# Two graph layers on one core: four more source tiles in slots, one gathered tile fewer, and picked rows weighed by ScalarE alone

## The chip, the cores and the metric

The kernel runs on one core of a Trainium2 chip. The metric is the device time of one execution in microseconds. Three runs of the kernel before took 2555.05, 2556.9 and 2561.38 us, median 2556.9. Five engines work beside each other and wait for each other through semaphores: TensorE (PE; its weight loads are PEld), VectorE (DVE), ScalarE (ACT), GpSimd (POOL), and SyncE (SP), which here only issues transfers.

## The reference

6,250 nodes with 128 features, 106,250 edges sorted by destination, four edge types and an edge weight. First a GCN of three layers and a log-softmax, then a weighted relational network of two layers:

```python
def _gcn_conv(x, src, dst, norm, W, b, num_nodes):
    h = x @ W
    msg = h[src] * norm[:, None]
    out = jax.ops.segment_sum(msg, dst, num_segments=num_nodes)
    return out + b

def _rgcn_conv(x, src, dst, edge_type, edge_weight, W, root, bias):
    xj = x[src]
    m = jnp.zeros((xj.shape[0], W.shape[2]), dtype=x.dtype)
    for r in range(W.shape[0]):
        mask = (edge_type == r).astype(x.dtype)[:, None]
        m = m + mask * (xj @ W[r])
    m = m * edge_weight[:, None]
    out = jax.ops.segment_sum(m, dst, num_segments=x.shape[0])
    return out + x @ root + bias
...
x = _layernorm(x + _L0_gnn_ref(...), axis=-1)
x = _layernorm(x + _L1_gnn_ref(...), axis=-1)
```

The second network is the part that the change is about: every destination node sums, over its incoming edges, the weighted rows of the sources, each through the matrix of its edge's type.

## The kernel before

**The GCN.** The nodes are 49 tiles of 128. A dense, blocked adjacency matrix (14 blocks of 448 columns) is built during the first GCN layer and read back from DRAM for the second and third. Beside the products of the second layer VectorE ranks the edges for the later network: for each of 64 parts, `find_buckets` makes a one-hot of the edge's source tile, BUCKETS x 13 columns wide, and sums it along the row (a scan); `keep_ranks` adds what TensorE summed over the partitions, masks it and reduces it to one rank for each edge. Five parts are done beside each block but the first two (none and four), and the block's last 14 products wait for the fifth. Beside the third layer the edges are moved into their slots (`move_edges`).

**The two aggregations** (d = 0 and 1). The sorted edges are 64 parts of 13 x 128, and each part's destinations lie in a window of 112 nodes. For a part, the edges whose source lies in the first BUCKETS = 32 node tiles get a slot each, up to CAP = 32 for a tile, so 1,024 slots in BT = 8 tiles. All other edges go to OT = 6 gathered tiles, whose rows are already multiplied by their type's matrix and lie in a table in DRAM (`rel_table`). A part passes through these functions:

- SP, `load_part`: the slots' list (256 KB) and a record with keys, weights and indices.
- DVE: `make_picks` (L1125) one-hot of the list; `make_keys` (L1133) one-hots of type and destination, one for each slot tile; `make_hots` (L1149) weighted one-hots for the gathered tiles.
- PE, `pick` (L1660): products of 32 x 128 that pick source rows into PSUM, two halves (high and low float16 parts) for each bucket, eight slot tiles in the two banks of `pa`.
- ACT, `keep_picks` (L749 through `activation`): each picked tile times its weight to float16, the high part. DVE, `keep_low` (L1140): the same product again from PSUM, less the high part, to float16.
- PE, `key_sums` (L1673): the kept rows times the key one-hots, sums for each type and destination in `pc`. ACT, `keep_sums`: moves them to SBUF.
- POOL, `gather_parts` (L679): OT indirect transfers of 128 rows, four parts deep.
- PE, `close_window` (L1683, L1688): gathered rows times their one-hots, then the sums times the types' matrices; DVE, `add_window` (L1157) adds the window to the result.

The order on each engine is written out. PE takes, in turn, the picks of part i, the key sums of part i-1 and the window of part i-2 (`summed_parts`); DVE goes through `part_step`, ACT through `act_parts`. Each waits by counts of semaphores. `picks_kept`, the lists and the one-hots have two buffers, the records and gathered rows four.

**The ends of the aggregations.** EARLY = 6 of the 7 node chunks are finished before the last parts are, since no edge of the last six parts goes there. Work on these chunks stands between the last parts: after the first aggregation ReLU (`relu_sums`) and the rows of the second table (`second_rows`, L1758; `rel_rows_out`), after the second the transposes (`turn_sums`), `last_norm` and the output. If the edges don't fit their slots and gathered tiles, a flag sends both aggregations to a dense sweep instead.

Of the kernel before, what the change touches and what calls it, by code (L numbers as in the profile page):

```python
# [33 lines left out]
P = 128  # L34
# [36 lines left out]
BUCKETS = 32  # L71
CAP = 32
BT = BUCKETS * CAP // P
OT = 6
# [6 lines left out]
DEPTH = 4  # L81
BUILT_FIRST = 4
# [55 lines left out]
class Parts:  # L138


    def __init__(self, sem, landed):
# [5 lines left out]
        self.picked = sem("part_picked")  # L147
        self.high_made = sem("part_high_made")
# [40 lines left out]
def build(nc, x, src, dst, slots, first_dst, edge_type, weight, gcn_w, gcn_b, rel_w1, rel_w2,  # L189
# [9 lines left out]
    with ctx:  # L199
# [106 lines left out]
        def in_kept(at, words):  # L306
# [13 lines left out]
        over16 = in_bucket.rearrange("p s n -> p (s n)")  # L320
        over_so_far = so_far.rearrange("p s n -> p (s n)")
        slot_f = in_kept(at + TILES // 2 + 5 * half_hot, TILES)
        assert at + TILES // 2 + 5 * half_hot + TILES <= kept_at[0] - TILES
# [12 lines left out]
        list_rows = in_kept(0, PARTS * BT // 2).bitcast(F16)\  # L336
            .rearrange("p (q n) -> p q n", n=P)
# [9 lines left out]
        recs = dis[:, at:at + DEPTH * REC].rearrange("p (q n) -> p q n", q=DEPTH)  # L347
        assert at + DEPTH * REC <= NODES
        g16_all = g16[:, :, :, :].rearrange("p a t f -> p (a t f)")
        x_parts = g16_all[:, 0:2 * BUCKETS * F].rearrange("p (a t f) -> p a t f", a=2, t=BUCKETS)  # L350
        picks_kept = g16_all[:, 2 * BUCKETS * F:2 * BUCKETS * F + 4 * BT * F]\
            .rearrange("p (s a t f) -> p s a t f", s=2, a=2, t=BT)
        spare = big[:, ACC + 2 * NODES:ACC + 2 * NODES + 2 * BT * P].bitcast(F16)
# [172 lines left out]
        def _(sp):  # L526
# [65 lines left out]
            for d in range(REL_LAYERS):  # L592
# [10 lines left out]
                with sp.If(sparse_slow == 0):  # L603
                    if d == 0:
                        sp.wait_ge(lists_stored, 16 * (PARTS * BT // P))
# [131 lines left out]
        def _(act):  # L737
            act.sem_inc(pair_kept, 2)
            act.sem_inc(stage_kept, 2)
            act.sem_inc(hops.sums_kept, 2)  # L740
            act.sem_inc(b_free, 1)
# [137 lines left out]
            with act.If(sparse_slow == 0):  # L879
                act.wait_ge(once_summed, LISTS_TURNED)  # L880
                activation(list_rows, pc[:, 0, :].rearrange("p (q n) -> p q n", n=P), ACT.Copy)\
                    .then_inc(lists_kept, 1)
                act.wait_ge(lists_kept, 1)
                for q in range(PARTS * BT // P):
                    act.dma_start(list_dram[q * P:(q + 1) * P, :], list_rows[:, q, :]).then_inc(lists_stored, 16)
# [49 lines left out]

            def keep_picks(d, at):
# [30 lines left out]
            def late_rows(i):  # L967
                if LATE + 4 <= i:
                    rel_rows_out(i - LATE - 4, 1)

            with act.If(sparse_slow == 0):
                act_parts(0, late_rows)
                for c in range(PARTS + 1 - LATE - 4, EARLY):
# [27 lines left out]
            def late_norm(i):  # L1001
                if LATE + 3 <= i:
                    last_norm(i - LATE - 3)

            with act.If(sparse_slow == 0):
                act_parts(1, late_norm)
                for c in range(PARTS + 1 - LATE - 3, EARLY):
# [9 lines left out]
        def _(v):  # L1017
# [13 lines left out]
            v.sem_inc(hops.low_made, 2)  # L1031
# [89 lines left out]
            def make_picks(d, at):  # L1121

                v.wait_ge(hops.list_landed[at.s], at.uses(2, 16, 16 * (PARTS // 2 * d + 1)))
                v.wait_ge(hops.picked, at.count(2, 2 * PARTS * d + 2))
# [944 lines left out]
```

## Time and profile before

| | |
|---|---|
| profiled execution, device time | 2560.65 us |
| its span, first to last instruction | 2558.9 us |
| median of the runs | 2556.9 us |
| PE busy | 2216.8 us (87%) |
| DVE busy | 2091.9 us (82%) |
| ACT busy | 875.9 us (34%) |
| POOL busy | 863.9 us (34%) |
| the two aggregations, from the first key sums of each to those of the last undisturbed part | 1481.53 to 1937.55 us, 2035.49 to 2478.07 us |
| granted TensorE clock, mean | 0.957 |

A share of the whole span says little here, as the stages have different limits. The trace is read by stage, and in a stage by what the engine that others wait for does itself. Busy time of PE and PEld overlaps; a duration of an instruction holds a fixed part that overlaps with the next one, so costs are taken from start to start where rows allow it.

### The profile page before, as it was taken

What the parts mean: (1) busy time and instruction counts of PE and PEld (TensorE: products, weight loads), DVE (VectorE), ACT (ScalarE), POOL (GpSimd) and SP (SyncE); (2) the same over time, 40 slices, a digit from 0 to 9 for tenths busy, and PEclk for the clock granted to TensorE, in tenths of its full rate; (3) what the DMA queues carried; (4) which work ended last, traced back from release to release, by engine and by line L of the source; (5) the groups of instructions that cost most, each with busy time, mean ns of one, the idle gap of its engine ahead of it and who ended that gap; (6) DMA issues with size and microseconds to landing.
All of it is one profiled execution on the core that took longest, in us unless ns stands there. A gap on an engine that the chain in (4) does not pass through costs nothing.

```text
span 2558.9 us, 64137 instructions
## 1 busy us (share of the span) xinstructions
PE 2216.8 (87%) x21067; PEld 1477.9 (58%) x21067; DVE 2091.9 (82%) x6045; ACT 875.9 (34%) x1955; POOL 863.9 (34%) x892
## 2 busy tenths in 40 slices
PE   8984899999999997799994898888889898888883
PEld 8973566666654445444552366666655376665662
DVE  5558999999778888788888598888885498888886
ACT  0021777777410001000003643333334443333333
POOL 0022011111100000000002077777775377777771
PEclk9996799999999998899997999999999999999996
DMA  3000344444599885677842533333334433333332
GB/s 86 0 27 0 143 188 197 176 176 176 213 342 289 287 287 166 208 243 246 253 135 69 202 97 88 89 92 88 91 91 142 152 97 93 87 90 91 87 86 65
DMA packets 128413, 366.85 MB, mean 143 GB/s; under 512 B 48258, under 2 KB 56172, under 8 KB 126540
## 3 DMA queue, kind: packets, MB, share of 16 engines
q1 hardware_dynamic: 93340, 311.55, 35.8%
q0 software_dynamic: 25200, 52.09, 8.2%
q10 hardware_dynamic: 9792, 2.17, 0.4%
q8 instruction: 46, 0.75, 0.1%
q14 instruction: 35, 0.29, 0.0%
HBM read 255.99 MB, written 109.73 MB: 143 GB/s over the span
## 4 chain that ended last, share of the span: by engine, by line
POOL 24%; issue 23%; DVE 22%; PE 17%; DVEq 2%; ACT 2%; DMA 1%; POOLq 0%; ACTq 0%; SPq 0%
POOL kept L679 24%; DVE kept L1317 8%; PE pa L1887 5%; PE pw L1758 2%; PE pb L1758 2%; PE pc L1673 2%; DVE kept L1312 1%; PE pa L1827 1%; DVE kept L1435 1%; DVE kept L1377 1%; DVE kept L1441 1%; DVE kept L1389 1%; DVEq L1317 1%; DVE kept L1393 1%; PE pb L1683 1%
## 5 line engine op out<-in xcount | busy, mean ns | idle before, releaser
L679 POOL DMA_INDIRECT kept<-rel_table,dis x768 | 750.0, 977 | 370.5 <-issue 231.7
L1887 PE MATMUL pa<-big,g 128*128 128x448 f16 x2744 | 541.1, 355 | 4.8 <-issue 4.8
L1673 PE MATMUL pc<-dis,g 128*128 128x448 f16 x2048 | 417.1, 358 | 6.2 <-DVE g L1140 6.2
L749 ACT ACTIVATE g<-pa,dis 128x128 f16<-128x128 f32 x1024 | 278.8, 382 | 418.2 <-PE pa L1660 398.7
L1887 PEld LDWEIGHTS pa<-big,g 128*128 128x128 f16 x2744 | 263.1, 99 | 240.0 <-issue 11.7
L1140 DVE SCALAR_TENSOR_TENSOR g<-pa,dis,g 128x128 f16<-128x128 f32 x1024 | 286.7, 341 | 45.0 <-ACT g L749 44.3
L1317 DVE TENSOR_SCALAR kept<-iota,kept 128x196 f16<-128x196 f16 x1568 | 317.7, 274 | 0.0
L1827 PE MATMUL pa<-big,g 128*128 128x448 f16 x1372 | 315.8, 353 | 0.8 <-POOL big L702 0.8
L1673 PEld LDWEIGHTS pc<-dis,g 128*128 128x128 f16 x2048 | 192.1, 99 | 189.2 <-issue 9.4
L1133 DVE TENSOR_SCALAR dis<-iota,dis 128x448 f16<-128x448 f16 x1024 | 294.1, 347 | 0.3 <-PE pc L1673 0.3
L1683 PE MATMUL pb<-dis,kept 128*128 128x112 f32 x1536 | 199.0, 279 | 108.9 <-DMA kept<-rel_table,dis 107.5
L1683 PEld LDWEIGHTS pb<-dis,kept 128*128 128x128 f32 x1536 | 183.0, 191 | 155.2 <-issue 119.3
L749 ACT ACTIVATE big<-pw 128x784 f32 (+2 forms) x245 | 190.8, 779 | 89.2 <-PE pw L1844 41.3
L749 ACT ACTIVATE big<-pb 128x784 f32 (+2 forms) x245 | 190.6, 778 | 62.5 <-PE pb L1844 46.8
L1149 DVE TENSOR_SCALAR dis<-iota,dis 128x112 f32<-128x112 f32 x768 | 201.5, 352 | 0.0
L1827 PEld LDWEIGHTS pa<-big,g 128*128 128x128 f16 x1372 | 130.0, 97 | 65.8 <-POOL big L702 1.2
L749 ACT ACTIVATE hT<-hT,bg (+1 forms) x42 | 28.0, 666 | 374.5 <-DVE hT L1307 374.5
L1646 PE MATMUL pb<-big 128*98 128x64 f16 x832 | 152.8, 363 | 3.6 <-DVE big L1059 3.6
L702 POOL TENSOR_TENSOR big<-big,ident 128x128 f16 (+3 forms) x56 | 26.5, 502 | 383.0 <-ACT big L749 383.0
L690 POOL TENSOR_TENSOR hT<-hT,dis (+1 forms) x28 | 39.5, 1410 | 342.8 <-ACT hT L749 342.8
L1646 PEld LDWEIGHTS pb<-big 128*98 128x98 f16 x832 | 152.6, 280 | 3.7 <-DVE big L1059 3.7
L1660 PE MATMUL pa<-g,big 128*32 128x128 f16 x8192 | 140.6, 221 | 15.5 <-DVE g L1140 11.4
(265 smaller groups left out, 2606.5 us busy)
## 6 DMA issues: line engine op xcount, KB each, us to landing
big<-a_dram SPq DMA_DIRECT2D x196, 784.0 KB, 4.2
a_dram<-big SPq DMA_DIRECT2D x14, 5488.0 KB, 15.2
big<-list_dram SPq DMA_DIRECT2D x128, 256.0 KB, 3.3
rel_table<-big SPq DMA_DIRECT2D x98, 256.0 KB, 2.1
kept<-rel_table,dis POOLq DMA_INDIRECT x768
dis<-rec_dram SPq DMA_DIRECT2D x128, 31.0 KB
out<-big SPq DMA_DIRECT2D x6, 448.0 KB
rec_dram<-kept ACTq DMA_DIRECT2D x64, 31.0 KB, 2.9
```

Source lines behind the costliest of these rows:

```text
L679: pool.indirect_dma_start(out=part_rows[:, at.q * OT + t, :], out_offset=None, in_=rel_tables[d], in_offset=bass.IndirectOffsetOnAxis(ap=r ...
L749: return act.activation(out_, in_, func, **kw)
L1133: hot = v.tensor_scalar(keys_hot[:, at.s, t, :], iota16[:, :], recs[:, at.q, ST + t:ST + t + 1], None, ALU.is_equal)
L1140: low = v.scalar_tensor_tensor(picks_kept[:, at.s, 1, t, :], pa[:, u, (t % 4) * P:(t % 4 + 1) * P], recs[:, at.q, 3 * ST + t:3 * ST + t + ...
L1149: hot = v.tensor_scalar(whots[:, at.s, t, :], iota[:, 0:WIN], recs[:, at.q, 2 * ST + n:2 * ST + n + 1], recs[:, at.q, 3 * ST + n:3 * ST + ...
L1317: hot = v.tensor_scalar(key_hot[t][:, r * 2 + h, :], iota16[:, 0:DKEYS], key_t[:, bass.ds(w0 * 2 + (r * 2 + h), 1)], None, ALU.is_equal)
L1646: mm = pe.matmul(pb[0:HI, 0, 0:LO], hi_hot[:, s, :, k], lo_hot[:, s, :, k], start=False, stop=False, skip_group_check=True)
L1660: mm = pe.matmul(pa[a * CAP:(a + 1) * CAP, u, t * P:(t + 1) * P], picks[:, at.s, g * CAP:(g + 1) * CAP], x_parts[:, half, g, :], start=(ha ...
L1673: mm = pe.matmul(pc[:, at.s, 0:KEYS], picks_kept[:, at.s, half, t, :], keys_hot[:, at.s, t, :], start=(t == 0 and half == 0), stop=(t == B ...
L1683: mm = pe.matmul(pb[:, at.s, 0:WIN], part_rows[:, at.q * OT + t, :], whots[:, at.s, t, :], start=(t == 0), stop=False)
L1827: mm = pe.matmul(pa[:, s, 0:GB], g16[:, part, hi, :], a_blocks[:, s, hi, :], start=(part == 0 and hi == 0), stop=(part == 1 and hi == NODE ...
L1887: mm = pe.matmul(pa[:, s, 0:GB], g16[:, half, h, :], a_blocks[:, s, h, :], start=(h == 0 and half == 0), stop=(h == NODE_TILES - 1 and hal ...
```

## The change

BUCKETS goes from 32 to 36, OT from 6 to 5. So BT goes from 8 to 9 slot tiles, and ST = BT + OT stays 14. The ninth tile of picked rows goes to a bank of `pw`, so the picks have three banks (BANKED: tiles 0 to 3, 4 to 7, and 8). The picked rows are weighed once, by ScalarE, into a float32 tile `weighed` in SBUF (`weigh`); ScalarE rounds that to the high part (`keep_high`), and VectorE subtracts the two for the low part (`keep_low`). A bank is free for the next part's picks when `weigh` has read it, and no longer only after `keep_low`. As `pw` is now used by picks until the last part, and `picks_kept` lies in the last three chunks of `hT`, the early chunks' work moves behind the parts: it begins at step 64 of the loops in place of step 61 or 62.

```diff
-BUCKETS = 32
+BUCKETS = 36
 CAP = 32
 BT = BUCKETS * CAP // P
-OT = 6
+OT = 5
+
+BANKED = [range(t, min(t + 4, BT)) for t in range(0, BT, 4)]
+BANKS = len(BANKED)
...
+        weighed = g16_all[:, at:at + 2 * BT * F].bitcast(F32).rearrange("p (t f) -> p t f", f=F)
+
+        at = (CHUNKS - 3) * CN
+        picks_kept = hT[:, at:at + 2 * BT * F].bitcast(F16).rearrange("p (s a t f) -> p s a t f", s=2, a=2, t=BT)
...
+            def weigh(d, at, u):
+
+                act.wait_ge(hops.picked, at.count(BANKS, BANKS * (PARTS * d + 2) + u + 1))
+                act.wait_ge(hops.low_made, at.count(BANKS, BANKS * PARTS * d + u + 1))
+                for t in BANKED[u]:
+                    a = activation(weighed[:, t, :], bank_of_picks(u)[:, (t % 4) * P:(t % 4 + 1) * P], ACT.Copy,
+                                   scale=recs[:, at.q, 3 * ST + t:3 * ST + t + 1])
+                a.then_inc(hops.weighed, 1)
+
+            def keep_high(d, at, u):
+                tiles = slice(BANKED[u][0], BANKED[u][-1] + 1)
+                act.wait_ge(hops.weighed, at.count(BANKS, BANKS * (PARTS * d + 1) + u + 1))
+                activation(picks_kept[:, at.s, 0, tiles, :], weighed[:, tiles, :], ACT.Copy).then_inc(hops.high_made, 1)
+
             def keep_picks(d, at):
 
                 act.wait_ge(hops.rec_landed[at.q], at.uses(DEPTH, 16, 16 * (PARTS // DEPTH * d + 1)))
                 act.wait_ge(hops.keyed, at.count(1, PARTS * d + 1))
-                for u in range(2):
-                    act.wait_ge(hops.picked, at.count(2, 2 * PARTS * d + u + 5))
-                    for t in range(u * 4, u * 4 + 4):
-                        a = activation(picks_kept[:, at.s, 0, t, :], pa[:, u, (t % 4) * P:(t % 4 + 1) * P], ACT.Copy,
-                                       scale=recs[:, at.q, 3 * ST + t:3 * ST + t + 1])
-                    a.then_inc(hops.high_made, 1)
+                for u in range(BANKS + 1):
+                    if u < BANKS:
+                        weigh(d, at, u)
+                    if u > 0:
+                        keep_high(d, at, u - 1)
...
             def late_rows(i):
-                if LATE + 4 <= i:
-                    rel_rows_out(i - LATE - 4, 1)
+                if i >= PARTS:
+                    rel_rows_out(i - PARTS, 1)
...
             def keep_low(d, at, u):
-                v.wait_ge(hops.high_made, at.count(2, 2 * PARTS * d + u + 1))
-                for t in range(u * 4, u * 4 + 4):
-                    low = v.scalar_tensor_tensor(picks_kept[:, at.s, 1, t, :], pa[:, u, (t % 4) * P:(t % 4 + 1) * P],
-                                                 recs[:, at.q, 3 * ST + t:3 * ST + t + 1], picks_kept[:, at.s, 0, t, :],
-                                                 op0=ALU.mult, op1=ALU.subtract)
-                low.then_inc(hops.low_made, 1)
+                tiles = slice(BANKED[u][0], BANKED[u][-1] + 1)
+                v.wait_ge(hops.high_made, at.count(BANKS, BANKS * PARTS * d + u + 1))
+                v.tensor_tensor(picks_kept[:, at.s, 1, tiles, :], weighed[:, tiles, :], picks_kept[:, at.s, 0, tiles, :],
+                                ALU.subtract).then_inc(hops.low_made, 1)
...
                 pe.wait_ge(hops.picks_made, at.count(1, PARTS * d + 3))
-                for u in range(2):
-                    pe.wait_ge(hops.low_made, at.count(2, 2 * PARTS * d + u + 1))
-                    for t in range(4):
+                for u in range(BANKS):
+                    pe.wait_ge(hops.weighed, at.count(BANKS, BANKS * PARTS * d + u + 1))
+                    bank = pa[:, u, :] if u < 2 else pw[:, 0, :]
+                    for t in BANKED[u]:
```

`make_keys`, `make_picks`, `make_hots`, `gather_parts`, `find_buckets` and `keep_ranks` keep their text and follow BT, OT and BUCKETS.

ScalarE, one part inside the loop of `act_parts`; `pa` and `pw` are the banks of picks, `dis` (before) and `big` (now) hold the records, `g` held `picks_kept` and holds `weighed` now, `hT` holds `picks_kept` now. Before:

```order
L749 ACTIVATE g<-pa,dis 128x128 x4
L941 REGISTER_ALU
L749 ACTIVATE g<-pa,dis 128x128 x4
L948 REGISTER_ALU
L749 ACTIVATE dis<-pc,tiny 128x448
```

And now:

```order
L759 ACTIVATE g<-pa,big 128x128 x4
L957 REGISTER_ALU
L759 ACTIVATE g<-pa,big 128x128 x4
L759 ACTIVATE hT<-g 128x512
L957 REGISTER_ALU
L759 ACTIVATE g<-pw,big 128x128
L759 ACTIVATE hT<-g 128x512
L759 ACTIVATE hT<-g 128x128
L980 REGISTER_ALU
L759 ACTIVATE dis<-pc,tiny 128x448
```

Nine weighing instructions stand where eight stood, and three roundings of a bank each are new, so the first rounding comes after the second bank's weighing.

VectorE, one part inside the loop of `aggregate_parts`, from the picks of the next part to the one-hots of the gathered tiles. Before:

```order
L1125 TENSOR_SCALAR big<-big,own_p 128x1024
L1157 ISA
L1157 TENSOR_TENSOR big<-big,pb 128x112
L1133 TENSOR_SCALAR dis<-iota,dis 128x448 x4
L1140 SCALAR_TENSOR_TENSOR g<-pa,dis,g 128x128 x4
L1133 TENSOR_SCALAR dis<-iota,dis 128x448 x4
L1140 SCALAR_TENSOR_TENSOR g<-pa,dis,g 128x128 x4
L1149 TENSOR_SCALAR dis<-iota,dis 128x112 x6
```

And now:

```order
L1157 TENSOR_SCALAR big<-big,own_p 128x1152
L1187 ISA
L1187 TENSOR_TENSOR big<-big,pb 128x112
L1165 TENSOR_SCALAR dis<-iota,big 128x448 x4
L1172 TENSOR_TENSOR hT<-g,hT 128x512
L1165 TENSOR_SCALAR dis<-iota,big 128x448 x5
L1172 TENSOR_TENSOR hT<-g,hT 128x512
L1172 TENSOR_TENSOR hT<-g,hT 128x128
L1179 TENSOR_SCALAR dis<-iota,big 128x112 x5
```

Eight products from PSUM became three subtractions in SBUF, there is one key one-hot more and one gathered one-hot fewer.

TensorE, the last parts of the first aggregation (the rows with `wr,hT` are those of the second table). Before:

```order
L1683 MATMUL pb<-dis,kept 128x112 x6
L1688 MATMUL pb<-dis,wr 128x112 x4
L1758 MATMUL pw<-wr,hT 128x512 x7
L1660 MATMUL pa<-g,big 32x128 x64
L1673 MATMUL pc<-dis,g 128x448 x16
L1683 MATMUL pb<-dis,kept 128x112 x6
L1688 MATMUL pb<-dis,wr 128x112 x4
L1758 MATMUL pw<-wr,hT 128x512 x7
```

And now:

```order
L1694 MATMUL pa<-g,big 32x128 x64
L1694 MATMUL pw<-g,big 32x128 x8
L1707 MATMUL pc<-dis,hT 128x448 x18
L1717 MATMUL pb<-dis,kept 128x112 x5
L1722 MATMUL pb<-dis,wr 128x112 x4
L1707 MATMUL pc<-dis,hT 128x448 x18
L1717 MATMUL pb<-dis,kept 128x112 x5
L1722 MATMUL pb<-dis,wr 128x112 x4
L1792 MATMUL pw<-wr,hT 128x512 x7
```

The first rows of the second table now come after the last picks and the last key sums; a part has 72 picks, 18 key products and 5 gathered products where it had 64, 16 and 6.

## Rows read from the trace of the kernel before

**Rows 1.** Busy time by stage: stretch, length, engines, clock, DMA share, GB/s.

```profile
699.00:1007.00 308.00, 286.49 (x1581) 155.75 (x1579) 263.14 (x381) 18.68 (x25) 21.19 (x15) 0.97 0.88 291
...
1470.00:1942.00 472.00, 409.39 (x6232) 290.04 (x6231) 408.56 (x1502) 176.58 (x566) 359.14 (x368) 0.99 0.35 90
```

**Rows 2.** Timeline, PE, an early part of the second aggregation: start, length.

```profile
2072.89 1.08 PE L1660 MATMUL pa<-g,big 128*32 128x128 f16 x64
...
2073.90 3.20 PE L1673 MATMUL pc<-dis,g 128*128 128x448 f16 x16
...
2076.93 1.49 PE L1683 MATMUL pb<-dis,kept 128*128 128x112 f32 x12
...
2078.26 1.06 PE L1688 MATMUL pb<-dis,wr 128*128 128x112 f32 x8
...
2079.24 0.96 PE L1660 MATMUL pa<-g,big 128*32 128x128 f16 x56
```

**Rows 3.** Timeline, a later part: POOL's first transfers of two parts, PE's wait.

```profile
1702.29 0.94 POOL L679 DMA_INDIRECT kept<-rel_table,dis  x1 [0.31 <-issue]
...
1709.94 0.94 POOL L679 DMA_INDIRECT kept<-rel_table,dis  x1 [0.30 <-issue]
...
1711.66 1.56 PE L1683 MATMUL pb<-dis,kept 128*128 128x112 f32 x12 [0.97 <-DMA kept<-rel_table,dis]
```

**Rows 4.** Timeline, key sums of parts 0 and 61, then 0 and 60.

```profile
1481.53 2.78 PE L1673 MATMUL pc<-dis,g 128*128 128x448 f16 x7
...
1937.55 3.20 PE L1673 MATMUL pc<-dis,g 128*128 128x448 f16 x16
...
2035.49 2.05 PE L1673 MATMUL pc<-dis,g 128*128 128x448 f16 x5
...
2478.07 3.20 PE L1673 MATMUL pc<-dis,g 128*128 128x448 f16 x16
```

**Rows 5.** Timeline, DVE and ACT, the part of rows 2.

```profile
2071.84 1.56 DVE L1149 TENSOR_SCALAR dis<-iota,dis 128x112 f32<-128x112 f32 x6
...
2073.68 2.18 ACT L749 ACTIVATE g<-pa,dis 128x128 f16<-128x128 f32 x8 [2.18 <-PE pa L1660]
...
2073.91 1.06 DVE L1133 TENSOR_SCALAR dis<-iota,dis 128x448 f16<-128x448 f16 x4
...
2074.89 1.11 DVE L1140 SCALAR_TENSOR_TENSOR g<-pa,dis,g 128x128 f16<-128x128 f32 x4
```

**Rows 6.** ACT groups by line and shape: count, busy us, mean ns, idle before.

```profile
L749 ACT ACTIVATE g<-pa,dis 128x128 f16<-128x128 f32 x1024 | 278.8, 382 | 418.2 <-PE pa L1660 398.7 <-issue 19.2 <-ACT big L749 0.2
...
L934 ACT ACTIVATE g<-big,tiny 128x512 f16<-128x512 f32 x1 | 0.7, 722 | 0.2 <-ACT big L749 0.2
```

**Rows 7.** The chain that ended last, two blocks of the second GCN layer.

```profile
794.23 2.67 PE pa L1887 x14
...
813.80 2.67 PE pa L1887 x14
```

**Rows 8.** Timeline, DVE, one ranking step in such a block.

```profile
801.42 0.58 DVE L1377 TENSOR_TENSOR kept<-iota,kept 128x416 f16<-128x416 f16 x1
802.03 1.02 DVE L1382 TENSOR_TENSOR_SCAN kept<-kept 128x416 f16<-128x416 f16 x1
...
804.91 0.58 DVE L1377 TENSOR_TENSOR kept<-iota,kept 128x416 f16<-128x416 f16 x1
```

**Rows 9.** Timeline, DVE, a scan of twice the width.

```profile
1021.41 1.89 DVE L1405 TENSOR_TENSOR_SCAN kept<-kept 128x832 f16<-128x832 f16 x1
```

**Rows 10.** Timeline, PE, rows of the second table back to back.

```profile
1985.96 6.92 PE L1758 MATMUL pw<-wr,hT 128*128 128x512 f32 x14 [0.91 <-ACTq L896]
...
1993.78 6.91 PE L1758 MATMUL pw<-wr,hT 128*128 128x512 f32 x14 [0.91 <-ACTq L896]
```

**Rows 11.** Timeline, DVE, first instructions of two last norms.

```profile
2530.03 1.08 DVE L1597 TENSOR_TENSOR big<-pw,big 128x896 f32<-128x896 f32 x1
...
2537.25 1.08 DVE L1597 TENSOR_TENSOR big<-pw,big 128x896 f32<-128x896 f32 x1
```

More of the change, by code:

```diff
@@ L81 @@
 DEPTH = 4
+LIST_TILES = -(-PARTS * BT // P)
 BUILT_FIRST = 4
@@ L147, in __init__ @@
         self.picked = sem("part_picked")
+        self.weighed = sem("part_weighed")
         self.high_made = sem("part_high_made")
@@ L346, in build @@
         at += 2 * KEYS
[L347 to L348 removed]
+        assert at <= NODES
         g16_all = g16[:, :, :, :].rearrange("p a t f -> p (a t f)")
         x_parts = g16_all[:, 0:2 * BUCKETS * F].rearrange("p (a t f) -> p a t f", a=2, t=BUCKETS)
[L351 to L353 removed]
+        at = 2 * BUCKETS * F
+        weighed = g16_all[:, at:at + 2 * BT * F].bitcast(F32).rearrange("p (t f) -> p t f", f=F)
+        at = (CHUNKS - 3) * CN
+        picks_kept = hT[:, at:at + 2 * BT * F].bitcast(F16).rearrange("p (s a t f) -> p s a t f", s=2, a=2, t=BT)
+        at = ACC + 2 * NODES + 2 * BT * P
+        recs = big[:, at:at + DEPTH * REC].rearrange("p (q n) -> p q n", q=DEPTH)
+        assert at + DEPTH * REC <= NODE_TILES * GB
+        spare = big[:, ACC + 2 * NODES:at].bitcast(F16)
         picks = spare[:, 0:2 * BT * P].rearrange("p (s n) -> p s n", s=2)
@@ L740, in _ @@
             act.sem_inc(hops.sums_kept, 2)
+            act.sem_inc(hops.weighed, BANKS)
             act.sem_inc(b_free, 1)
@@ L880, in _ @@
                 act.wait_ge(once_summed, LISTS_TURNED)
[L881 to L885, printed above, removed]
+                for b, first in enumerate(range(0, LIST_TILES, 4)):
+                    tiles = range(first, min(first + 4, LIST_TILES))
+                    n = min(P, PARTS * BT - tiles[-1] * P)
+                    if n < P and len(tiles) > 1:
+                        raise ValueError("a last tile of lists with fewer rows has a bank of its own")
+                    activation(list_rows[0:n, first:tiles[-1] + 1, :],
+                               pc[0:n, b, 0:len(tiles) * P].rearrange("p (q n) -> p q n", n=P), ACT.Copy)\
+                        .then_inc(lists_kept, 1)
+                    act.wait_ge(lists_kept, b + 1)
+                    for q in tiles:
+                        act.dma_start(list_dram[q * P:q * P + n, :], list_rows[0:n, q, :]).then_inc(lists_stored, 16)
             def rel_rows_out(c, d, beside=None):
@@ L967, in late_rows @@
             def late_rows(i):
-                if LATE + 4 <= i:
-                    rel_rows_out(i - LATE - 4, 1)
+                if i >= PARTS:
+                    rel_rows_out(i - PARTS, 1)
             with act.If(sparse_slow == 0):
                 act_parts(0, late_rows)
-                for c in range(PARTS + 1 - LATE - 4, EARLY):
+                for c in range(1, EARLY):
                     rel_rows_out(c, 1)
@@ L1001, in late_norm @@
             def late_norm(i):
-                if LATE + 3 <= i:
-                    last_norm(i - LATE - 3)
+                if i >= PARTS:
+                    last_norm(i - PARTS)
             with act.If(sparse_slow == 0):
                 act_parts(1, late_norm)
-                for c in range(PARTS + 1 - LATE - 3, EARLY):
+                for c in range(1, EARLY):
                     last_norm(c)
@@ L1172, in part_step @@
                     make_keys(d, at, range(BT // 2, BT))
-                    keep_low(d, at, 1)
+                    for u in range(1, BANKS):
+                        keep_low(d, at, u)
                 if 1 <= i <= PARTS or not whole:
@@ L1193, in aggregate_parts @@
                     single(i)
-                    if i >= LATE + 3:
+                    if i >= PARTS:
                         v.wait_ge(hops.window_added, LATE + PARTS * d + 2)
-                        early(i - LATE - 3)
+                        early(i - PARTS)
+                for c in range(3, EARLY):
+                    early(c)
                 v.wait_ge(hops.window_added, PARTS * (d + 1) + 2)
@@ L1943, in _ @@
             pe.wait_ge(h3_ready, 1)
-            for q in range(PARTS * BT // P):
-                mm = pe.matmul(pc[:, 0, q * P:(q + 1) * P], slot_lists[:, q * P:(q + 1) * P], ident16[:, :],
+            for q in range(LIST_TILES):
+                n = min(P, PARTS * BT - q * P)
+                mm = pe.matmul(pc[0:n, q // 4, (q % 4) * P:(q % 4 + 1) * P], slot_lists[:, q * P:q * P + n], ident16[:, :],
                                start=True, stop=True)
@@ L1996, in _ @@
                 summed_parts(0, late_rows)
-                for c in range(PARTS + 2 - LATE - 4, EARLY):
+                for c in range(2, EARLY):
                     second_rows(c)
@@ L2013, in _ @@
                 summed_parts(1, late_sums)
-                for c in range(PARTS + 2 - LATE - 3, EARLY):
+                for c in range(2, EARLY):
                     turn_sums(c)
```

39 lines of the change are left out of this document (20 added, 19 removed).

## The prediction, made blind

> **What bounds the kernel now.** I read the busy times by stage first. The reader is to see that the two aggregations are almost a thousand microseconds of the span, that in the first PE and DVE are busy for 409 of 472 us each and POOL for 359, and that the second GCN layer has PE busy for 286 of 308 us and DVE for 263 [rows 1]. Shares so alike don't name the limit, so next came the timeline inside an aggregation, at two places.
>
> Early in an aggregation PE never waits. The four phases of a part start 1.01, 3.03, 1.33 and 0.98 us apart, and the next part's picks 6.35 us after this one's [rows 2]. Later POOL sets the pace: its first transfers for two parts start 7.65 us apart, 1.275 us for each of six, and PE waits 0.97 us for gathered rows [rows 3]. The four-deep buffers let PE run ahead for a dozen parts, then they are used up. From the key sums of part 0 to those of part 61 it is 456.0 us, from part 0 to part 60 of the second aggregation 442.6 us, 898.6 us for 121 parts, 7.43 us each [rows 4]. So a part costs 7.65 us for most of the way and could cost 6.35 us if POOL were faster.
>
> In the second GCN layer the chain of waits goes through the ranking: the last 14 products of two blocks start 19.57 us apart [rows 7], and between them DVE goes through five ranking steps of 3.49 us [rows 8]. The 98 products of a block need about 18.5 us of PE at the pace of rows 2 (3.03 us for 16), so DVE's steps, not PE, set the block.
>
> **The change part by part.**
>
> *POOL.* Five transfers in place of six: 5 x 1.275 = 6.38 us a part.
>
> *PE.* Picks 72 for 64: 1.01 to 1.14 us. Key products 18 for 16: 3.03 to 3.41. Gathered products 10 passes for 12: 1.33 to 1.11. The types' products stay at 0.98. The sum is 6.64 us [rows 2]. That is above POOL's 6.38, so PE becomes the bound. The picks now wait for `weighed` rather than for `keep_low`, which comes earlier; worth nothing where PE has no wait, and rows 2 have none.
>
> *DVE.* Per part it loses eight products (2 x 1.11 us) and a sixth of the gathered one-hots (1.56 to 1.30), and gains one key one-hot (0.27) [rows 5]. The three subtractions have no row of their kind. Bounds: no less than one of the old products each, 3 x 0.28 = 0.8, and no more than 2 x 1.11, since they touch 9 tiles in 3 instructions where 8 instructions touched 8. I take 1.6. DVE loses about 0.6 us a part and stays below PE, which it also did before in the early parts. Price: nothing, hidden beside PE; if DVE were the bound, it would be a gain.
>
> *ACT.* Nine weighings: 0.27 us each at the pace of rows 5 (8 in 2.18), 0.38 each by the lone duration [rows 6]. Three roundings: 0.72 for a bank by the nearest row, from SBUF, float32 to float16, 512 wide, and 0.38 for the single tile [rows 6]. With the copy of the sums (at most 0.72) a part takes 2.43 + 1.82 + 0.72 = 5.0 us if they follow each other closely, 6.0 if every one takes its lone duration. Both are under 6.64. I take 5.0, since rows 5 are the same shape on the same engine. What must be on time is the low part: from the start of the picks ACT begins 0.79 us later [rows 2, 5]; two banks weighed 2.2, rounding 0.7, third bank 0.3, roundings 0.7 and 0.4, then a hand-over and the last subtraction, some 0.8: 5.9 us. PE asks for it at 6.64 + 1.14 = 7.8 us. The slack is 1.9 us.
>
> The Trainium skill says on "ScalarE: Activation LUTs", section "Rules for kernel authors", that products belong on VectorE rather than ScalarE. The trace does not bear that out for this shape: 0.27 us a tile on ACT and 0.28 on DVE [rows 5]. By that rule the weighing would be dearer on ScalarE than what VectorE is spared; the first rival below prices such a ScalarE.
>
> *Sum of the aggregations.* 121 x 6.64 = 803.4 us for 898.6: **-95.2 us**.
>
> *Ranking.* BUCKETS x 13 goes from 416 to 468 columns, an eighth more. Twice the columns take a scan from 1.02 to 1.89 us [rows 8, 9], so about 0.15 us of an instruction is fixed. A step has five instructions: 3.49 - 0.75 = 2.74 us that grow by an eighth, 0.34 us. Bounds: 0.30 if the reduction grows by one column a cycle, 0.44 if all of 3.49 us grows. In a block four whole steps and the first two instructions of the fifth (0.16) lie before the last 14 products, 1.53 us; the rest of the fifth lies beside them. Eleven blocks follow each other so, and the last has five whole steps before the scale of the next layer, 1.9 us: **+18.7 us** (16 to 24). Nothing hides this, since DVE sets the block; if PE's 18.5 us were really 19.57, it would still all be added. Moving the edges beside the third layer keeps ST = 14 and its cost.
>
> *Ends of the aggregations.* After the first one the six late rows of the table now lie behind the parts. Counted from the key sums of part 61: before, the last of these rows end near 71 us. Now: 5.5 (rest of that step) + 6.6 + 5.5 + 6.9 (first rows) + 2.1 (last window) + 5 x 7.8 + 6.9, as rows back to back start 7.8 us apart [rows 10]: 72.5, **+1.5 us**. After the second, norms are 7.2 us apart [rows 11] and sit behind each other: from the key sums of part 60, 24.3 us to the last key sums and window, 1.1 to the first norm, five norms of 7.2 to the sixth, then 21.7 to the end as before: 83 for 80.8 us, **+2.2 us**. Before, norms and parts took turns on DVE, so little is lost by putting them behind each other.
>
> *Small.* A sixth chunk of kept node rows (36 tiles for 32), about 0.4 more for ACT and 0.8 for DVE in each aggregation; half a microsecond at each start for the longer hand-over; a fifth list tile: **+3.7 us** together.
>
> -95.2 + 18.7 + 1.5 + 2.2 + 3.7 = -69.1 us. The profiled execution took 2560.65 us itself, so 2491.6 us; it lies 3.75 us above the median of the runs, and I forecast that median: **2488 us**. A part could cost 7.2 us (898.6 - 26.1 over 121) before the gain is gone.
>
> **The rivals.**
>
> 1. *ScalarE becomes the bound: slower.* Lone durations give 6.0 us a part; six waits, each costing a full hand-over of 0.25 us (half of the picks' 1.08 us past their start is 2073.43, ACT starts at 2073.68 [rows 2, 5]), add 1.5: 7.5 us, 104 us more than forecast, 2592 us. It decides from 7.2 us a part. Against it: eight weighings in 2.18 us, and four of the six waits are for work long done. Chance 0.08.
>
> 2. *POOL stays the bound.* Its margin is only 0.26 us. If two of the five transfers are held for the length of a key one-hot (0.27), a part takes 6.92 us and the kernel 2522 us. Rows 3 speak against it: six transfers are evenly 1.275 us, with DVE full of such one-hots. The Trainium skill ("SBUF — State Buffer", "Who interferes with whom") says that a VectorE instruction in a two-port mode locks GpSimd out of writing descriptors for its whole length; this rival is what that rule would make of more one-hots. Chance 0.08.
>
> 3. *PE waits for the low part.* The chain of 5.9 us would have to grow by 2.5 us for a part of 7.2 us; then 2556 us, no change. For it: ACT's and DVE's waits are now in turns; against it: 1.9 us of slack. Chance 0.05.
>
> 4. *It falls back.* The slots and gathered tiles might not hold the edges, and the dense sweep would run. Counted over the reference's edge list, the fullest part leaves 633 edges for 640 places, so it should not. Chance 0.01, far slower.
>
> **How the numbers follow.** The forecast has 0.78. Its own range is 2476 to 2500 us (a part of 6.55 to 6.7 us, the ranking's 16 to 24, the ends 4 us either way). With the second rival the range for 8 in 10 is 2474 to 2524. About 0.3% is what a measurement of this kernel can tell from no change. Faster: forecast and second rival and part of the third, 0.87. Same: most of the third, 0.04. Slower: the first, the fourth, 0.09.
>
> **What would show it.** Phases of a part on PE 6.6 us apart from the first part to the last, without waits for gathered rows. POOL's transfers with idle time for the records or used rows between parts. DVE waiting on ACT for about a microsecond a part. Blocks of the second GCN layer 21.1 us apart. Last norms 7.2 us apart behind the last part. I am wrong if PE's key sums wait for `keep_low`, if PE's transfer wait is still there, or if the blocks don't stretch.

## The result and the profile after

The changed kernel takes 2484.8 us (median of 4 runs, 2483.4 to 2487.56). The kernel before took 2558.74 us in the same comparison, so the ratio is 0.9713, with a 95% interval of 0.9697 to 0.9730. The forecast of 2488 us was a ratio of 0.9731. The spans of the profiled executions, 2485.5 and 2558.9 us, differ by 73.4 us; the forecast's sum was 69.1.

The first look goes to the key sums of the same parts as in [rows 4]. PE's timeline of the changed kernel; the columns are start, length, engine, line, operation:

```profile
1500.69 6.31 PE L1707 MATMUL pc<-dis,hT 128*128 128x448 f16 x18 [2.22 <-DVE hT L1172]
...
1906.20 3.01 PE L1707 MATMUL pc<-dis,hT 128*128 128x448 f16 x15
...
2008.53 4.81 PE L1707 MATMUL pc<-dis,hT 128*128 128x448 f16 x17 [2.38 <-DVE hT L1172]
...
2405.35 2.82 PE L1707 MATMUL pc<-dis,hT 128*128 128x448 f16 x14
```

From part 0 to part 61 it is now 405.5 us (456.0 before), from part 64 to part 124 396.8 us (442.6). The three stretches between these starts and the two ends of the span account for all of the difference: 19.2 us more up to the first key sums, 50.5 and 45.8 us less in the aggregations, 4.4 us more between them and 0.7 us less at the end.

Next one part of the second aggregation, from the picks of one part to those of the next, which answers to [rows 2, 5] and, for POOL, to [rows 3]:

```profile
2238.64 1.08 PE L1694 MATMUL pa<-g,big 128*32 128x128 f16 x64
2238.68 0.94 POOL L688 DMA_INDIRECT kept<-rel_table,big  x1 [0.30 <-issue]
2239.50 2.17 ACT L759 ACTIVATE g<-pa,big 128x128 f32<-128x128 f32 x8 [2.02 <-PE pa L1694]
2239.55 0.28 PE L1694 MATMUL pw<-g,big 128*32 128x128 f16 x8
2239.70 0.51 DVE L1157 TENSOR_SCALAR big<-big,own_p 128x1152 f16<-128x1152 f16 x1
2239.76 3.58 PE L1707 MATMUL pc<-dis,hT 128*128 128x448 f16 x18
2239.92 1.10 POOL L688 DMA_INDIRECT kept<-rel_table,big  x1 [0.30 <-issue]
...
2241.33 0.94 POOL L688 DMA_INDIRECT kept<-rel_table,big  x1 [0.30 <-issue]
2241.51 0.68 ACT L759 ACTIVATE hT<-g 128x512 f16<-128x512 f32 x1
...
2242.22 0.69 DVE L1172 TENSOR_TENSOR hT<-g,hT 128x512 f16<-128x512 f32 x1 [0.84 <-ACT hT L759]
...
2242.58 1.15 POOL L688 DMA_INDIRECT kept<-rel_table,big  x1 [0.30 <-issue]
...
2243.18 1.26 PE L1717 MATMUL pb<-dis,kept 128*128 128x112 f32 x10
...
2244.03 0.94 POOL L688 DMA_INDIRECT kept<-rel_table,big  x1 [0.30 <-issue]
2244.26 0.88 DVE L1172 TENSOR_TENSOR hT<-g,hT 128x512 f16<-128x512 f32 x2
2244.28 1.06 PE L1722 MATMUL pb<-dis,wr 128*128 128x112 f32 x8
...
2245.27 1.08 PE L1694 MATMUL pa<-g,big 128*32 128x128 f16 x64
2245.28 0.94 POOL L688 DMA_INDIRECT kept<-rel_table,big  x1 [0.30 <-issue]
```

PE's phases are 1.12, 3.42, 1.10 and 0.99 us, 6.63 together, without a wait. VectorE waits 0.84 us for ScalarE's first rounding. But POOL shows something that the forecast didn't have. Its five transfers do not start 1.275 us apart. They start 1.24, 1.41, 1.25, 1.45 and 1.25 us apart, which is 6.60 us: as much as PE. The two long ones started while VectorE was at the one-hot of the list (L1157) and at the first subtraction (L1172).

The busy time in a stretch of 340 us and POOL's group in it (busy time and mean ns of one, then idle time by what ended it):

```profile
2060.00:2400.00 340.00, 340.00 (x5587) 249.30 (x5576) 297.02 (x978) 220.61 (x669) 261.98 (x257) 1.00 0.40 99
```

```profile
L688 POOL DMA_INDIRECT kept<-rel_table,big x257 | 262.2, 1020 | 78.3 <-issue 78.0 <-DMA big<-rec_dram 0.3
```

PE is busy for all 340.00 us. POOL's 262.2 us and the 0.30 us in front of each transfer make 340.5, so POOL never rests either. Still it is PE that a part waits for: PE has no wait, and POOL is some two parts ahead. The products of 2243.18 above use the rows of five transfers, of which this is the last:

```profile
2227.89 0.94 POOL L688 DMA_INDIRECT kept<-rel_table,big  x1 [0.30 <-issue]
```

It ends 14.3 us before them. In the kernel before, where PE waits for gathered rows, the last transfer of a late part ends only 2.0 us before the products that use it. What POOL would need if PE were faster, this profile can't say.

The second GCN layer, answering to [rows 7]: VectorE's scaling of two successive blocks.

```profile
885.71 0.69 DVE L1340 SCALAR_TENSOR_TENSOR hT<-pa,tiny,dis 128x448 f32 x1 [1.00 <-PE pa L1921]
...
906.76 0.68 DVE L1340 SCALAR_TENSOR_TENSOR hT<-pa,tiny,dis 128x448 f32 x1 [0.98 <-PE pa L1921]
```

Blocks are 21.05 us apart (19.57 before). At the end of the kernel, the first instructions of the last norms, as in [rows 11]:

```profile
2430.48 1.09 DVE L1630 TENSOR_TENSOR big<-pw,big 128x896 f32<-128x896 f32 x1 [3.84 <-PE pw L2007]
...
2437.71 1.08 DVE L1630 TENSOR_TENSOR big<-pw,big 128x896 f32<-128x896 f32 x1
...
2451.30 1.04 DVE L1630 TENSOR_TENSOR big<-pw,big 128x896 f32<-128x896 f32 x1
...
2457.59 1.04 DVE L1630 TENSOR_TENSOR big<-pw,big 128x896 f32<-128x896 f32 x1
```

They are 7.23 us apart while the last windows are still added, and 6.3 us behind that.

### The profile page after: what moved, and what is told of

The parts are those of the page before. It is cut to its first block, busy times and chain, and to the rows that moved or that the text cites. A ratio compares the mean times of both kernels' runs of the same rounds, so it can differ in the third digit from the quotient of the medians.

```text
span 2485.5 us, 67120 instructions
## 1 busy us (share of the span) xinstructions
PE 2233.3 (90%) x22096; PEld 1502.2 (60%) x22096; DVE 2027.0 (82%) x5408; ACT 1069.0 (43%) x2470; POOL 776.5 (31%) x764
## 4 chain that ended last, share of the span: by engine, by line
PE 48%; DVE 23%; issue 16%; DVEq 2%; ACT 2%; DMA 0%; POOL 0%; ACTq 0%; SPq 0%; POOLq 0%
PE pc L1707 18%; DVE kept L1350 8%; PE pb L1717 6%; PE pa L1921 5%; PE pa L1694 5%; PE pb L1722 5%; PE pw L1792 2%; PE pb L1792 2%; DVE kept L1410 2%; PE pa L1861 1%; DVE kept L1345 1%; DVE kept L1468 1%; DVE kept L1422 1%; DVE kept L1474 1%; DVEq L1350 1%
## 5 line engine op out<-in xcount | busy, mean ns | idle before, releaser
L688 POOL DMA_INDIRECT kept<-rel_table,big x640 | 660.0, 1031 | 353.2 <-issue 192.0
L1707 PE MATMUL pc<-dis,hT 128*128 128x448 f16 x2304 | 462.1, 355 | 4.6 <-DVE hT L1172 4.6
L759 ACT ACTIVATE g<-pa,big 128x128 f32<-128x128 f32 x1024 | 278.2, 382 | 275.0 <-PE pa L1694 259.6
L1707 PEld LDWEIGHTS pc<-dis,hT 128*128 128x128 f16 x2304 | 216.2, 98 | 207.9 <-issue 5.1
L1165 DVE TENSOR_SCALAR dis<-iota,big 128x448 f16<-128x448 f16 x1152 | 327.4, 348 | 0.4 <-PE pc L1707 0.4
L1172 DVE TENSOR_TENSOR hT<-g,hT 128x512 f16<-128x512 f32 (+1 forms) x384 | 201.4, 550 | 107.5 <-ACT hT L759 107.4
L759 ACT ACTIVATE hT<-g 128x512 f16<-128x512 f32 (+1 forms) x384 | 199.6, 575 | 0.0
L1717 PEld LDWEIGHTS pb<-dis,kept 128*128 128x128 f32 x1280 | 162.9, 192 | 12.0 <-issue 0.5
L1179 DVE TENSOR_SCALAR dis<-iota,big 128x112 f32<-128x112 f32 x640 | 169.2, 355 | 0.0
L1717 PE MATMUL pb<-dis,kept 128*128 128x112 f32 x1280 | 161.8, 273 | 0.0
```

Source lines behind the costliest of these rows:

```text
L688: pool.indirect_dma_start(out=part_rows[:, at.q * OT + t, :], out_offset=None, in_=rel_tables[d], in_offset=bass.IndirectOffsetOnAxis(ap=r ...
L759: return act.activation(out_, in_, func, **kw)
L1165: hot = v.tensor_scalar(keys_hot[:, at.s, t, :], iota16[:, :], recs[:, at.q, ST + t:ST + t + 1], None, ALU.is_equal)
L1172: v.tensor_tensor(picks_kept[:, at.s, 1, tiles, :], weighed[:, tiles, :], picks_kept[:, at.s, 0, tiles, :], ALU.subtract).then_inc(hops.lo ...
L1179: hot = v.tensor_scalar(whots[:, at.s, t, :], iota[:, 0:WIN], recs[:, at.q, 2 * ST + n:2 * ST + n + 1], recs[:, at.q, 3 * ST + n:3 * ST + ...
L1707: mm = pe.matmul(pc[:, at.s, 0:KEYS], picks_kept[:, at.s, half, t, :], keys_hot[:, at.s, t, :], start=(t == 0 and half == 0), stop=(t == B ...
```

## The experiments

The change is an exchange of 4 source tiles for one gathered tile, another way of weighing, a wider ranking, and early chunks moved behind the parts. The first four runs take these apart and ask what sets a part. Two surprises among them led to the next runs.

**The exchange without the new weighing.** ScalarE writes the high part from PSUM and VectorE forms the product again, as before, now for nine tiles in three banks; PE's picks wait for the low part.

```diff
...
-                tiles = slice(BANKED[u][0], BANKED[u][-1] + 1)
+                bank = pa[:, u, :] if u < 2 else pw[:, 0, :]
...
-                v.tensor_tensor(picks_kept[:, at.s, 1, tiles, :], weighed[:, tiles, :], picks_kept[:, at.s, 0, tiles, :],
-                                ALU.subtract).then_inc(hops.low_made, 1)
+                for t in BANKED[u]:
+                    low = v.scalar_tensor_tensor(picks_kept[:, at.s, 1, t, :], bank[:, (t % 4) * P:(t % 4 + 1) * P],
+                                                 recs[:, at.q, 3 * ST + t:3 * ST + t + 1], picks_kept[:, at.s, 0, t, :],
+                                                 op0=ALU.mult, op1=ALU.subtract)
+                low.then_inc(hops.low_made, 1)
...
-                    pe.wait_ge(hops.weighed, at.count(BANKS, BANKS * PARTS * d + u + 1))
+                    pe.wait_ge(hops.low_made, at.count(BANKS, BANKS * PARTS * d + u + 1))
```

> The changed kernel (36 tiles with slots, 5 gathered, three banks of picks), but weighed as before: ScalarE writes the high part straight from PSUM, VectorE forms the same product again from PSUM for the low part, and a bank is free after that. My theory, that TensorE sets the pace of a part and that moving the weighing to ScalarE was worth little by itself: VectorE gives 9 products of 0.28 us for subtractions of 0.69 and 0.88, so 0.95 us more, but no longer waits 0.85 us for the late first rounding; parts stay at 6.62 us, total 2480 to 2492 us. The rival, that the move to ScalarE is what lets TensorE set the pace: VectorE's 5.75 us busy a part becomes 6.7 us, and the picks wait for the low part to free their bank; parts of 6.7 to 7.0 us, total 2495 to 2531 us.

Measured: 2485.2 us, ratio 0.9707 (0.9694 to 0.9720), the same as the changed kernel. Busy time in the same stretch as above:

```profile
2060.00:2400.00 340.00, 340.00 (x5517) 249.39 (x5516) 334.50 (x1281) 156.15 (x510) 256.87 (x256) 1.00 0.39 98
```

PE is again busy for all of it, and VectorE for 334.50 us in place of 297.02. The whole gain comes with the exchange; what the new weighing takes off VectorE is worth nothing here.

**The new weighing without the exchange.**

```diff
-BUCKETS = 36
+BUCKETS = 32
...
-OT = 5
+OT = 6
```

> The changed kernel with 32 tiles with slots and 6 gathered tiles again: the new weighing and the work of the early chunks behind the parts remain. My theory, that six transfers on GpSimd set the pace of the kernel before: parts of 7.4 us on average as before, late parts at 7.65, total 2555 to 2566 us, no gain. The rival, that weighing on ScalarE by itself shortens a part: TensorE's four phases would run at 6.4 to 6.6 us a part, total 2440 to 2465 us (without the wider ranking).

Measured: 2628.85 us, ratio 1.027 (1.0254 to 1.0286). Both theories miss: it is slower than the kernel before by 69 us. POOL's transfers and VectorE's subtractions in one part:

```profile
2299.37 0.94 POOL L688 DMA_INDIRECT kept<-rel_table,big  x1 [0.30 <-issue]
...
2300.35 0.69 DVE L1172 TENSOR_TENSOR hT<-g,hT 128x512 f16<-128x512 f32 x1 [1.93 <-ACT hT L759]
2300.61 1.24 POOL L688 DMA_INDIRECT kept<-rel_table,big  x1 [0.30 <-issue]
...
2302.12 0.68 DVE L1172 TENSOR_TENSOR hT<-g,hT 128x512 f16<-128x512 f32 x1
2302.16 1.45 POOL L688 DMA_INDIRECT kept<-rel_table,big  x1 [0.30 <-issue]
...
2303.92 0.94 POOL L688 DMA_INDIRECT kept<-rel_table,big  x1 [0.30 <-issue]
```

A transfer that starts 0.04 us into a subtraction of 0.68 us takes 1.45 us, one that starts 0.26 us into it 1.24 us, and the others 0.94. Each long one delays all that follow.

**The ranking's width alone, in the kernel before.** The one-hot, scan, sums and reduction get 36 x 13 columns; edges of the four added tiles are still gathered.

```diff
-                                iota16[:, 0:BUCKETS].unsqueeze(2).to_broadcast([P, BUCKETS, PT]),
+                                iota16[:, 0:RANKED].unsqueeze(2).to_broadcast([P, RANKED, PT]),
...
+                then(v.scalar_tensor_tensor(over16, grp16, float(BUCKETS), over16, op0=ALU.is_ge, op1=ALU.max))
```

> The kernel before with one edit: the ranking is 36 x 13 columns wide in place of 32 x 13, and edges of the four added tiles are still gathered (one more instruction in the placing of the edges says so). My theory, that the ranking's width alone lengthens the second GCN layer: blocks 21.06 us apart in place of 19.58, 17.9 us more in all, total 2573 to 2580 us. The rival, that the width is hidden and the layer became longer for another reason: total 2555 to 2562 us.

Measured: 2576.9 us, ratio 1.0062 (1.0047 to 1.0078), 17 us more than before. The last 14 products of two blocks, from the chain that ended last:

```profile
776.64 2.67 PE pa L1889 x14
797.69 2.67 PE pa L1889 x14
```

They are 21.05 us apart, as in the changed kernel. This is the price of the four tiles' ranking, and in this order nothing hides it.

**TensorE relieved.** The low parts' products are left out of the key sums, and what they add is missing from the result.

```diff
-                    for half in range(2):
-                        mm = pe.matmul(pc[:, at.s, 0:KEYS], picks_kept[:, at.s, half, t, :], keys_hot[:, at.s, t, :],
-                                       start=(t == 0 and half == 0), stop=(t == BT - 1 and half == 1))
+                    mm = pe.matmul(pc[:, at.s, 0:KEYS], picks_kept[:, at.s, 0, t, :], keys_hot[:, at.s, t, :],
+                                   start=(t == 0), stop=(t == BT - 1))
```

> The changed kernel without the low parts' products in the key sums (9 products for 18; the low parts are still made, and what they add to the sums is left out). TensorE's part falls from 6.62 by 9 x 0.19 us to 4.9 us. My theory, that TensorE is the bound and GpSimd next, 0.25 us behind: parts of 6.35 to 6.4 us, TensorE waits for gathered rows, GpSimd has no idle time left, total 2452 to 2460 us. Rival one, that GpSimd or the chain through ScalarE and VectorE already holds the part: 6.6 us, total 2480 to 2486 us. Rival two, that GpSimd has more room than its five transfers of 1.275 us say: 5.8 us, set by VectorE's busy time, total 2380 to 2395 us.

Measured: 2483.84 us, ratio 0.9709 (0.9694 to 0.9724). Nine products fewer a part bring nothing; my theory falls and the first rival has the time right. POOL's group and PE's gathered products between 2060 and 2380 us:

```profile
L688 POOL DMA_INDIRECT kept<-rel_table,big x235 | 249.5, 1062 | 71.6 <-issue 70.1 <-DMA big<-rec_dram 1.5
...
L1716 PE MATMUL pb<-dis,kept 128*128 128x112 f32 x470 | 64.6, 286 | 57.6 <-DMA kept<-rel_table,big 57.3
```

PE now waits 57.3 us for gathered rows, and POOL (249.5 + 71.6 = 321.1 of 320 us) sets the pace. That pace is not the one that PE set before: 235 transfers are 47 parts, 6.8 us each. The early parts of each aggregation, while POOL's lead lasts, are 4.6 to 5.9 us apart, and only the mean over an aggregation, 6.62 and 6.60 us, is as before. That the total is the same to a microsecond is therefore chance. What it shows is that the changed kernel has no reserve on POOL, where the forecast had put 0.26 us a part.

**TensorE relieved and no subtractions.** The three subtractions are left out too, and a bare increment stands in their place, so that the low parts are not made at all.

```diff
...
-                v.tensor_tensor(picks_kept[:, at.s, 1, tiles, :], weighed[:, tiles, :], picks_kept[:, at.s, 0, tiles, :],
-                                ALU.subtract).then_inc(hops.low_made, 1)
+                v.sem_inc(hops.low_made, 1)
...
```

> As the run without the low parts' products, and VectorE's three subtractions a part are left out too (a bare increment stands in their place; the low parts are missing from the result). TensorE does the same as in that run, which took 2483.8 us with GpSimd always at work and TensorE waiting for gathered rows. My theory, formed from that run, that a transfer on GpSimd which starts while VectorE subtracts two SBUF tensors is held until the subtraction ends (1.20 us on average in place of 0.94): without them a part takes five transfers of 1.25 us and at most 0.16 more beside the one-hot of the list, 6.3 to 6.45 us, total 2452 to 2466 us. The rival, that GpSimd's 6.6 us a part have another cause (more transfers in flight, the records' place in another buffer): no change, 2480 to 2487 us.

Measured: 2433.47 us, ratio 0.9503 (0.9488 to 0.9517), 50 us less than with the subtractions. POOL's group between 2060 and 2330 us:

```profile
L688 POOL DMA_INDIRECT kept<-rel_table,big x211 | 206.1, 977 | 64.3 <-issue 61.6 <-DMA big<-rec_dram 2.7
```

The mean transfer falls from 1062 to 977 ns, and POOL still never rests (270.4 of 270 us). The cause is as expected and the effect larger than the range: from the key sums of part 0 to those of part 61 a part takes 6.30 us, in the second aggregation 6.20 us, against 6.62 and 6.60 with the subtractions. The expectation counted no part below POOL's pace, but the first few of each aggregation are 5.0 us apart, until the buffers are used up.

**32 and 6 with the low part from PSUM.** ScalarE weighs into SBUF and rounds as in the changed kernel, but VectorE forms the low part as in the diff of the first experiment.

> As the run with 32 tiles with slots, 6 gathered and the new weighing, which took 2628.9 us, but VectorE forms the low part from PSUM again, by one product for each tile, and a bank is free after that; ScalarE still weighs into SBUF and rounds. My theory, that the subtractions of two SBUF tensors hold GpSimd's transfers by 0.5 to 0.6 us a part: back to the pace of the kernel before, 7.65 us a part, total 2553 to 2570 us. The rival, that ScalarE's longer way to the high part makes that kernel slow: still 2615 to 2630 us.

Measured: 2579.89 us, ratio 1.0088 (1.0069 to 1.0108). 49 of the 69 us are gone, so the subtractions were the cause of those. The range was too low by 10 us, however. The key sums of parts 0, 61, 64 and 124 show where the rest lies:

```profile
1480.94 3.36 PE L1710 MATMUL pc<-dis,hT 128*128 128x448 f16 x9
...
1937.23 1.69 PE L1710 MATMUL pc<-dis,hT 128*128 128x448 f16 x8
...
2046.13 4.29 PE L1710 MATMUL pc<-dis,hT 128*128 128x448 f16 x11
...
2487.23 2.07 PE L1710 MATMUL pc<-dis,hT 128*128 128x448 f16 x10
```

The aggregations are back at 456.3 and 441.1 us, as in [rows 4]. But from part 61 to part 64 it is 108.9 us for 97.9, and from part 124 to the end of the span (2576.8) 89.6 for 80.8: 19.7 us. I put that down to the early chunks' work, which no longer lies beside the last parts: the rows of the second table begin 22.8 us behind the key sums of part 61 and end 80.0 us behind them, where it was 6.8 and 71.0 before. No run moves that work back by itself.

**TensorE relieved, weighed from PSUM.** The diffs of the first and the fourth experiment together.

> The changed kernel weighed as before (the low part from PSUM by VectorE), without the low parts' products in the key sums (what they add to the sums is left out), so that TensorE's part falls to 4.9 us. With the new weighing the same cut gave nothing (2483.8 us), as GpSimd's transfers, held by the subtractions, took 6.6 us and more a part. My theory, that the weighing from PSUM holds no transfer: five transfers of 1.25 us and at most 0.16 beside the one-hot of the list, or VectorE's 6.5 us busy a part, set 6.4 to 6.5 us, total 2448 to 2470 us. The rival, that GpSimd needs 6.6 us a part whatever VectorE does there: 2478 to 2487 us.

Measured: 2468.18 us, ratio 0.9643 (0.9626 to 0.9659), inside my range. Between 2060 and 2380 us, the busy times and PE's only waits:

```profile
2060.00:2380.00 320.00, 255.39 (x4853) 197.52 (x4852) 315.29 (x1221) 155.15 (x490) 246.52 (x242) 0.98 0.39 100
```

```profile
PE pa L1698 <- DVE hT L1174: 63.4, 47, 1.6
```

With this weighing it is VectorE (315.29 of 320 us) that comes next behind PE, at 6.51 us a part, as the second half of my theory had it. Its first half, that this weighing holds no transfer, does not stand. POOL's group in the same stretch:

```profile
L688 POOL DMA_INDIRECT kept<-rel_table,big x242 | 247.5, 1023 | 73.8 <-issue 67.1 <-DMA big<-rec_dram 6.7
```

The mean transfer is 1023 ns, as long as the 1020 ns of the changed kernel, and POOL never rests here either (247.5 + 73.8 = 321.3 of 320 us). Of 97 transfers that start beside a product, 14 take over 1.05 us, up to 1.96 us. But no part waits for them: the rows are ready 6 us or more before PE uses them.

**A stage outside the aggregations.** The last 14 products of a block [rows 7] stand behind the fifth ranking product on PE, and VectorE's next steps wait for the block. Here that product goes behind the 14.

```diff
-                    if 1 <= k <= len(steps_of):
+                    if layer == 1 and k == PIECES - 1 and len(steps_of) > 0:
+                        rank_in_part(steps_of[-1])
+                    elif 1 <= k <= len(steps_of) - (layer == 1):
                         (rank_in_part if layer == 1 else sum_slots)(steps_of[k - 1])
```

> The changed kernel, with the fifth ranking product of a block of the second GCN layer moved on TensorE from before the last 14 products to behind them. My theory, that these 14 products wait for VectorE's fifth ranking step and that the next block's steps wait for them in turn: blocks of 5 x 3.83 + 0.65 = 19.8 us in place of 21.06, 14 to 16 us less, total 2467 to 2472 us. The rival, that VectorE's work alone sets the block: no change, 2482 to 2488 us.

Measured: 2470.24 us, ratio 0.9649 (0.9633 to 0.9664). VectorE's scaling of two blocks:

```profile
859.44 0.67 DVE L1340 SCALAR_TENSOR_TENSOR hT<-pa,tiny,dis 128x448 f32 x1
...
879.43 0.67 DVE L1340 SCALAR_TENSOR_TENSOR hT<-pa,tiny,dis 128x448 f32 x1
```

The blocks are 19.99 us apart in place of 21.05, and VectorE no longer waits for the products. The run is 14.6 us shorter than the changed kernel, most of the 17 us that the wider ranking costs.

**Both that and the weighing from PSUM.**

> Both: the fifth ranking product moved behind the last 14, and the weighing as in the kernel before, with 36 tiles with slots and 5 gathered. If the two stages are separate, this gives what the moved product gives and nothing from the weighing, since TensorE's 6.62 us set a part either way: total 2466 to 2473 us. If the subtractions cost something that the changed kernel still pays, 2455 to 2465 us.

Measured: 2469.08 us, ratio 0.9646 (0.9633 to 0.9659). The gain of the moved product stands, and the weighing again makes no difference. This and the run before it are the fastest complete kernels of this study.

## Why the prediction came out right, and where a step failed

**The aggregations.** Forecast -95.2 us at 6.64 us a part, measured -96.3 (405.5 + 396.8 for 898.6), which is 6.63. PE's sum held in each of its phases, and PE waits for no gathered rows in either aggregation.

**POOL: the step that failed.** "5 x 1.275 = 6.38 us a part", with a margin of 0.26 us, was mis-sized. In the changed kernel POOL takes 6.60 us a part, with PE relieved 6.8, and there is no margin. Two errors lie in it. The 1.275 was a mean over a part, and the text said that the six are "evenly" so, which [rows 3] can't show, since they hold only the first transfer of two parts. In the trace most start 1.25 us apart and one 1.40:

```profile
2306.28 1.10 POOL L679 DMA_INDIRECT kept<-rel_table,dis  x1 [0.30 <-issue]
2307.68 0.94 POOL L679 DMA_INDIRECT kept<-rel_table,dis  x1 [0.30 <-issue]
2308.93 0.98 POOL L679 DMA_INDIRECT kept<-rel_table,dis  x1 [0.30 <-issue]
```

The long one is held by the one-hot of the list, and that hold stays when a transfer goes. This error is worth only some 0.03 us (5 x 1.25 + 0.15 = 6.40). The second and larger one is that the subtractions were priced by VectorE's time alone. Each transfer that starts within one is held for most of what is left of it. Between 2060 and 2400 us this meets one transfer in each of 51 parts, which then takes 1.21 us on average in place of 0.94. So five transfers undisturbed (6.23 us), 0.12 for the one-hot of the list and 0.26 for the subtraction make the 6.60 us. In the run without subtractions the late parts take 6.4 to 6.5 us, about what the forecast had. The old products would hardly have kept the margin either: in the run with the old weighing the mean transfer is 1009 ns in the same stretch, for 1020.

The second rival named such a mechanism, and gave it 0.08 with two key one-hots as the holders; what holds is mainly the subtraction. That the time came out all the same is partly luck. PE needs just as long, 6.63 against 6.60 us, and POOL's lead was not used up: in the first aggregation it falls from 15.1 us at part 0 to 8.8 at part 61, in the second it stays between 14.1 and 14.5 us from part 68 on. So steady a lead, with two engines that never pause, suggests that the holds adjust POOL's pace to VectorE's steps, which follow PE; no run shows that.

The Trainium skill ("SBUF — State Buffer", "Who interferes with whom") says that a VectorE instruction with two inputs in SBUF contends with a GpSimd instruction that reads SBUF. The subtractions have two inputs in SBUF, where the old products had one in PSUM, and the transfers take their indices from the records there; the trace agrees, with 1.24 and 1.45 us for transfers of 0.94 in the run with 32 and 6. No run separates the place of the inputs from the length of the instruction.

**VectorE.** The subtractions were taken as 1.6 us a part; they are 0.69 + 0.88. That they are hidden was right, and the first experiment shows that the old products would have been hidden as well.

**ScalarE and the low part.** The way from the picks to the low part was put at 5.9 us; it is 6.5 (2238.64 to 2245.14), and the slack 1.25 us in place of 1.9. The first and third rivals did not come.

**Ranking.** Forecast +18.7 us and blocks of 21.1. Measured are blocks of 21.05 us, and from the first block's start in this layer to that in the next 17.9 us more (718.68 to 1019.08 us before, 720.16 to 1038.50 now), with 17 us in the run with the width alone.

**The ends and the small terms.** The forecast was +7.4 us together; measured are +5.0: the two ends gave +4.4 and -0.7, and of the 19.2 us up to the first key sums 1.3 are not the ranking's. After the second aggregation 2.2 us more were expected, with norms 7.2 us apart to the sixth; after the third they shrink to 6.3 us, as VectorE has no windows left to add.

**What would show it.** Of the signs that the prediction listed, POOL's idle time between parts was not there. That sign, and not the total, was the one that told of the failed step.

## What to carry to other kernels

When work is taken off the engine that sets the pace, ask what the substitute does to the next engine: a cheaper instruction on an engine with room can lengthen another engine's. Read the pace of repeated instructions one by one before multiplying a mean, since what makes one of them long may stay when another goes. And an engine that is never idle is not shown to be the limit: look how long before their use its results are ready. How much reserve it has only a run shows in which the other engine is relieved, and there the time once a lead is used up counts, not the total alone.

## What the runs showed of the hardware

An indirect transfer's instruction on POOL takes 0.94 us, with 0.30 us in front of it, when VectorE does not hold it. Between 2100 and 2380 us of the changed kernel all 42 transfers that started within a subtraction of 512 columns took over 1.05 us (mean 1.21), and all 32 that started within the one-hot of the list (mean 1.10). Of 10 that started while VectorE was idle and 84 that started within a key one-hot, none did (each 0.94 to 0.95). In the kernel before, none of 78 that started beside a product from PSUM between 2150 and 2450 us took longer than 0.95 us. In the run with the old weighing 10 of 99 did between 2060 and 2400 us. The run of key one-hots that follows seems to hold them: this one took 1.75 us and ended 0.12 us behind a run of five.

```profile
2205.31 1.75 POOL L688 DMA_INDIRECT kept<-rel_table,big  x1 [0.30 <-issue]
2205.64 1.30 DVE L1166 TENSOR_SCALAR dis<-iota,big 128x448 f16<-128x448 f16 x5
```

Transfers of over 1.5 us meet about one part in four there and hardly any before; why stays open.
